# A graph-network kernel: finishing the edge counts earlier, and planning the dense product by a time budget in three PSUM banks

**Profiler page.** The page is one execution under the profiler, slowest core; times in us unless marked ns, Lnnn a source line. Parts: engine busy times, 40 slices in busy tenths (PEclk is TensorE's granted clock), DMA queues, the critical chain, the costliest instruction groups (busy, mean ns, idle before and its releaser), DMA issues. The chain is left out here.

```text
span 2275.2 us, 37284 instructions
## 1 busy us (share of the span) xinstructions
PE 1839.4 (81%) x13947; PEld 1511.1 (66%) x13947; DVE 1195.6 (53%) x1817; ACT 901.9 (40%) x1880; POOL 1563.0 (69%) x1642
## 2 busy tenths in 40 slices
PE   3277777787887888888888989989999989789785
PEld 3266767776776777677767767777777766756533
DVE  5347565574574565565565556575565531322325
ACT  1034454454454444444444444444444422222203
POOL 4377777777777777777777777777767777767400
PEclk9578988899888999999989999999999999889898
DMA  8934554555546556456556657666566765555456
GB/s 175 137 111 149 168 176 142 181 162 165 166 154 196 162 175 211 156 186 190 173 177 207 205 187 230 198 198 213 178 203 219 226 188 149 168 160 174 116 124 154
DMA packets 355673, 398.69 MB, mean 175 GB/s; under 512 B 125374, under 2 KB 289722, under 8 KB 354850
## 3 DMA queue, kind: packets, MB, share of 16 engines
q1 hardware_dynamic: 286818, 208.46, 31.9%
q0 software_dynamic: 52544, 108.57, 17.3%
q10 hardware_dynamic: 16128, 79.21, 9.1%
HBM read 306.54 MB, written 89.55 MB: 174 GB/s over the span
## 5 line engine op out<-in xcount | busy, mean ns | idle before, releaser
L672 POOL DMA_INDIRECT xg<-x_plus_be,src_all x1568 | 1492.0, 952 | 516.9 <-issue 469.6
L779 ACT CAST cb_r<-psC 128x392 f16<-128x392 f32 x784 | 369.6, 488 | 571.4 <-PE psC L1453 555.2
L1405 PE MATMUL psM<-WeT,eaT 128*128 128x128 f32 x3232 | 486.5, 300 | 112.7 <-DVE xg L1120 110.9
L1405 PEld LDWEIGHTS psM<-WeT,eaT 128*128 128x128 f32 x3232 | 452.3, 213 | 142.0 <-issue 127.5
L1517 PE MATMUL psD<-pn,parts_r 128*128 128x512 f16 (+1 forms) x1884 | 473.2, 391 | 70.8 <-DVE acc L1154 62.5
L755 ACT COPY eaT<-psT 128x512 f32<-128x512 f32 x404 | 235.6, 583 | 487.2 <-PE psT L1395 485.3
L1453 PE MATMUL psC<-lr 128*128 128x196 f16 x3136 | 395.4, 257 | 22.4 <-DVE lr L1140 22.4
L1395 PE MATMUL psT<-ident,ea 128*128 128x128 f32 x1616 | 271.6, 294 | 162.4 <-DVE acc L1106 75.3
L1416 PEld LDWEIGHTS psT<-hot,xg 128*128 128x128 f32 x3232 | 389.8, 194 | 15.2 <-issue 3.8
L1416 PE MATMUL psT<-hot,xg 128*128 128x40 f32 x3232 | 386.6, 280 | 0.0
L1120 DVE TENSOR_TENSOR xg<-psM,xg 128x512 f32<-128x512 f32 x404 | 259.4, 684 | 230.9 <-DMA xg<-x_plus_be,src_all 230.0
(11 more groups left out here) (156 smaller groups left out, 559.3 us busy)
## 6 DMA issues: line engine op xcount, KB each, us to landing
ea<-in_edge_attr SPq DMA_DIRECT2D x202, 512.0 KB
counts<-cb_r ACTq DMA_DIRECT2D x98, 784.0 KB
pn<-counts SPq DMA_DIRECT2D x132, 512.0 KB
xg<-x_plus_be,src_all POOLq DMA_INDIRECT x1568
pn<-counts SPq DMA_DIRECT2D x12, 384.0 KB
pn<-counts SPq DMA_DIRECT2D x35, 128.0 KB
pn<-in_x SPq DMA_DIRECT2D x2, 1536.0 KB, 21.0
x_plus_be<-pn SPq DMA_DIRECT2D x2, 1536.0 KB
```

The source lines that it names most:

```text
L672: pool.indirect_dma_start(rows_[:, j, :], None, table, bass.IndirectOffsetOnAxis(ap=index[:, j:j + 1], axis=0)).then_inc(signal, 16)
L779: nc.scalar.copy(to, psC[q % 2][:, 0:2 * KEYS].rearrange("p (b t d) -> p b t d", b=2, d=BD)).then_inc(c_ev, 1)
L1405: ins = nc.tensor.matmul(psM[h][:, j * D:(j + 1) * D], eaT[h][:, j, :], WeT[:, :], start=True, stop=True)
```

**Old kernel.**

| quantity | value |
|---|---|
| median of 3 runs | 2275.62 us (2275.46 to 2278.89) |
| the profiled execution's own time | 2276.9 us, span 2275.2 us |
| mean granted TensorE clock | 0.909 |
| PE busy | 1839.4 us (81%) |
| PE weight loads busy | 1511.1 us (66%) |
| POOL busy | 1563.0 us (69%) |
| DVE busy | 1195.6 us (53%) |
| ACT busy | 901.9 us (40%) |

**Reference program.**

```python
msg  = relu(x[src] + edge_attr @ We.T + be)          # layer 0
aggr = segment_sum(msg, dst, num_segments=N)
h = (1 + eps) * x + aggr
h = relu(batchnorm(h @ W1.T + b1)) @ W2.T + b2
x = layernorm(x + relu(layernorm(h) * ln_g + ln_b + x))

aggr = segment_sum(take(x, src) @ W, dst, num_segments=N)   # layer 1
return layernorm(x + aggr + x @ W_self)
```

**Patch.** The rate of the counts rises from 1.2 to 1.6 per step, so that the last of the 196 falls in step 129 (before: 170). The dense blocks of a step are no longer a fixed number (7, 5 or 3 by the step's counts) but as many as fit a budget: 9.6 us less 5.7 for the group, 1.7 for each count, 0.6 for each node stage on TensorE, at 0.66 per block. From two steps after the last count, runs go in turn to three banks (`psD` and the two count banks `psC`), and a run may start in the step in which another ended, in another bank.

```diff
-CRATE = 1.2
+CRATE = 1.6
+PE_STEP = 9.6
+PE_GROUP = 5.7
+PE_COUNT = 1.7
+PE_BLOCK = 0.66
+PE_NODE = 0.6
+BANKS = 3
     def budget(self, g):
+        nodes = sum(k in (0, 2, 4, 14, 16) for p in range(POS) for c, k in self.due.get((g, p), []))
         if g >= self.G:
-            return 4
-        n = len(self.cgs[g])
-        return (7, 5, 3)[n]
+            return PE_STEP - PE_GROUP
+        return PE_STEP - PE_GROUP - PE_COUNT * len(self.cgs[g]) - PE_NODE * nodes
+
+    def banks(self, g):
+        return 1 if g < self.cg_step[-1] + 2 else BANKS
     def dense_at(self):
...
-        g = spare = 0
-        self.first_run = {}
+        g, spare = 0, 0.0
         last_c = self.C - 1
+        self.bank = []
+        ended = [-1] * BANKS
+        turn = 0
         while any(c != last_c for s, c in left) or cur:
             room = self.budget(g) + spare
-            spare = 0
-            while room > 0:
+            while room >= PE_BLOCK:
                 if not cur:
-                    if self.blocks.get(g):
-                        spare = min(room, 3)
+                    n = self.banks(g)
+                    if ended[turn % n] >= g:
                         break
                     best = []
                     for s in range(self.SL):
...
                     if not best:
                         break
+                    self.bank.append(turn % n)
                     cur = self.start(slab, best, left)
                 self.blocks.setdefault(g, []).append(cur.pop(0))
-                room -= 1
+                if not cur:
+                    ended[turn % n] = g
+                    turn = (turn + 1) % n
+                room -= PE_BLOCK
+            spare = min(room, 2.0)
             g += 1
...
-        tail_banks = [psD, psC[0], psC[1], psT]
+        run_banks = [psD, psC[0], psC[1]]
+        tail_banks = run_banks + [psT]
...
-            k_ = (r_ - plan.final[0]) % 4 if r_ >= plan.final[0] else 0
+            k_ = (r_ - plan.final[0]) % 4 if r_ >= plan.final[0] else plan.bank[r_]
...
                     if prev is not None:
                         pe.wait_ge(p_ev, prev + 1)
-                    if r == plan.final[0]:
+                    if bank_of[r] is not psD:
+                        pe.wait_ge(c_ev, 4 * CG)
+                    if bank_of[r] is psT:
                         pe.wait_ge(s_acc, G)
-                        pe.wait_ge(c_ev, 4 * CG)
```

**Outcome.** Run time went down by 0.79%.

The changed kernel takes 2257.74 us (median of 4 runs, 2253.34 to 2259.43), the kernel before 2275.54 us beside it: a ratio of 0.9921, 95% interval 0.9904 to 0.9937, so about 18 us faster. The profiled execution took 2258.84 us at a span of 2257.0 us and a mean granted clock of 0.921.

What follows compares the result with a forecast made beforehand. GpSimd's gather stream was taken to bound the edge steps until the late ones, TensorE after that. Terms: -17 pace, -10 last group, -8 banks, +17 leftover, sum -18 us, less 6 us for two-count steps: 2264 us, range 2242 to 2284.

Steps and rivals of the forecast that it cites:

- dense blocks crowded behind the end of the counts: Late edge steps: gathers wait 26.5 us for TensorE's segment matmuls because dense blocks pile up after the last count.
- 17 us of pace: Late edge steps: with counts and blocks moved, steps hold the gather pace to the end, saving 17 us.
- the last group is no longer queued behind others: End of the edge steps: the last group no longer queues behind two others, about 10 us saved, an estimate.
- the adds between runs behind the last step: From 2182 to 2225 us: three banks remove waits for the add of some 0.75 us per run, about 8 us.
- the moved blocks: Edge steps: about 1.8 dense blocks per step before step 130 and 5.9 after; 17 us and about 10 us gained.
- The leftover: Behind the last edge step: about 100 dense blocks instead of about 59, adding 17 us.
- a gap of TensorE before 2182 us: After the edge steps: TensorE waited on node stages; leftover blocks fill this, some 10 us of their 27 us.
- Steps with two counts: Steps where VectorE builds two pairs of one-hots: 6 us taken off the gain.
- a leftover of 140 blocks: Behind the last step: nearer 140 blocks, and two-count steps lose pace early, giving 2287 us; slower had chance 0.20.

**Why the time was predicted well and the reason was not.**

The main cause is the three banks. A run of dense blocks is summed in one PSUM bank, and VectorE then adds it out of there; with one bank the next run waits for that add. With the banks alone in the kernel before, counts and blocks left in their steps, the time fell from 2275.44 to 2240.55 us (ratio 0.9839, 0.9815 to 0.9863). With the whole change but one bank it rose to 2294.14 us. The rest of the change, the earlier counts and the budget of 9.6 us per step, costs 17 us against the banks alone (2257.74 us against 2240.55 us), because it leaves 105 dense blocks behind the last edge step in place of 69. The measured gain of 18 us is the difference of the two. With a budget of 10.0 us, which leaves 61 blocks, the same rest gains 9.7 us against the banks alone (2230.87 us).

That the time came out near the 2264 us predicted is luck: terms that were wrong cancelled each other. Below, the tail is what follows the last segment sum, up to the end.

- **What bounds the late steps.** The prediction said TensorE, by dense blocks crowded behind the end of the counts, and took their spreading as the remedy. The first half holds: gathers waited 26.5 us for TensorE from 1850 to 2160 us before, and 0.9 us after. The second half is the step that failed. The same blocks in the same steps did not hold the gathers up once there were three banks: they waited no more for TensorE in that stretch. TensorE was late by a wait: with one bank, a new run waits for VectorE's add of the run ahead, which stands behind the group's own adds in VectorE's order, 1.08 us in every second step from 1850 to 1930 us. Behind three of these four waits the first twelve matmuls took 4.1 to 5.3 us in place of 2.6 us, at a granted clock of 0.50 to 0.66 in place of 1.00; with three banks the clock was 1.00 in that stretch, 0.91 before. The prediction had no term for the waits within the steps, nor for the clock. With the counts moved ahead alone the time stayed (ratio 1.0006, 0.9991 to 1.0021) and the waits for adds grew from 62.5 to 75.5 us. Spreading does help in part: with the earlier counts, the budget and one bank the last segment sum came 13 us earlier, and the tail grew by 31 us. The Trainium skill, page "Perfetto Trace Analysis", section "Optimizing Tensor Performance", Matmuls, advises that independent matmul groups rotate through different PSUM banks, so that evacuating one overlaps the matmuls of the next; this case agrees, with 35 us of 2275 us for the rotation alone.
- **The size of the steps' gain.** Forecast were 17 us of pace and 10 us because the last group is no longer queued behind others, 27 us in all; the last segment sum came 31.2 us earlier. The split was wrong: the last gather started 36.6 us earlier (2112.9 us against 2149.5 us), and from there to the end of the last segment sum it took 24.0 us in place of 18.6 us. The pace gained more than forecast and the queue at the end gained nothing.
- **What the banks were put down for.** The prediction gave them 8 us, only for the adds between runs behind the last step. With three banks alone the tail shrank by 7.9 us, and there the term is near: TensorE's waits for adds before dense blocks in the tail fell from 10.6 to 1.5 us, while 3.2 us of waits for loads of counts came in. The banks' main worth, 28.9 us within the steps, was put down to the moved blocks. The 27 us forecast for the moved blocks lie near the 28.9 us that the banks give there, which is why the sum came out near for a wrong reason.
- **The leftover.** About 100 blocks behind the last step were counted, 59 before; the plans have 105 and 69. The tail was forecast 9 us longer net of the banks (17 less 8) and is 13.0 us longer. The 17 us were 27 us for 41 blocks less 10 us that were to fill a gap of TensorE before 2182 us. There was no such gap: from the last segment sum to 2182.2 us, 14.1 us, TensorE was busy for 13.0 us. Against the banks alone the 36 blocks more lengthen the tail by 20.9 us, 0.58 us each, near the 0.65 us that a block takes. Waits for loads of counts, which no term stood for, are part of it: 6.6 us in the tail of the changed kernel, 3.9 us with the banks alone, 0.7 us before. That the leftover is what costs is shown by a budget of 10.0 us per step: 61 blocks behind the last step, a tail of 93.8 us in place of 120.1 us, and 2230.87 us.
- **Steps with two counts.** 6 us were taken off the gain for VectorE's second pair of one-hots. They cost next to nothing: from 400 to 800 us both kernels issued 320 gathers, and these waited 1.5 us for TensorE before and 1.2 us after. The steps' gain was forecast 4 us too small and the tail's loss 4 us too small; these two cancel, so this term is the 6 us between the 2264 us predicted and the 2258 us measured.
- **Slower.** The prediction's strongest way to a slower kernel was a leftover of 140 blocks; it was 105. With one bank and 113 blocks the changed kernel is slower than before, so the leftover can turn the change round where the banks don't pay for it.

**What to carry to other kernels.**

Where a step seems too full of matmuls, look in the chain of waits for what TensorE does between them: a bank that is emptied by an engine with other work ahead of it in its order can cost more than the emptying. Here an add of 0.68 us cost a wait of 1.08 us and, at three of the four waits looked at, 1.5 to 2.7 us in slower matmuls behind it. More banks may then be the main remedy. Spread work over steps by a budget only as tightly as the pace that bounds them allows, and count what the budget leaves behind the last step: there each block costs nearly its full time, 0.58 to 0.60 us of 0.65 us here.

**What the runs showed of the hardware.**

Where nothing held them up, the gathers kept their pace: 0.94 us each with about 0.30 us of issuing between them, 1.25 us from start to start, with the median of one at 944 to 947 ns in all six kernels though the work of TensorE and VectorE lay differently in each. That fixed pace, ten us for the eight gathers of a step, is what let work move between steps at little price up to it: the budget larger by 0.4 us per step moved the last segment sum by 2.5 us.
